# Expert stage: relu kept in its PSUM bank, weighted from there, and another split of the lower parts

## What was changed

ScalarE writes relu back into the PSUM pair that it reads, for the experts 2 to 7 of each half, and VectorE reads it there. Experts 0 and 1 of a half, whose weights lie in PSUM (pctx), keep their relu in SBUF, in one buffer each. The up projection that reuses a PSUM pair now waits for `weighted` where the relu lay in PSUM. VectorE takes piece 1 of the lower part for the steps 3, 5, 7, 9, 11, 13, 14 and 15, before 3 and 6 to 15; GpSimd takes the others.

```diff
-LOWER_BY_DVE = (3, *range(6, NQ * E))
+LOWER_BY_DVE = (*range(3, NQ * E - 1, 2), NQ * E - 2, NQ * E - 1)
...
-        act_r = [sb(f"relu{i}", [P, HC, QC]) for i in range(2)]
+        act_r = [sb(f"relu{i}", [P, HC, QC]) for i in range(SPREAD_PE)]
...
+        def relu_of(n):
+
+            return act_r[n % E] if n % E < SPREAD_PE else sc[n % 2]
...
                 if n >= 2:
-                    pe.wait_ge(s_relu, HC * (n - 1))
+                    if (n - 2) % E < SPREAD_PE:
+                        pe.wait_ge(s_relu, HC * (n - 1))
+                    else:
+                        pe.wait_ge(s_m, HC * (n - 1))
...
                 act.wait_ge(s_up, n + 1)
-                if n >= 2:
-                    act.wait_ge(s_m, HC * (n - 1))
+                if e < SPREAD_PE and n >= E:
+                    act.wait_ge(s_m, HC * (n - E + 1))
                 for k in range(HC):
-                    act.activation(act_r[n % 2][:, k, :], sc[n % 2][:, k, :], ACT.Relu,
+                    act.activation(relu_of(n)[:, k, :], sc[n % 2][:, k, :], ACT.Relu,
...
-                dve.tensor_tensor(act_m[n % HIDS][:, k, :], act_r[n % 2][:, k, :], weight, ALU.mult)\
+                dve.tensor_tensor(act_m[n % HIDS][:, k, :], relu_of(n)[:, k, :], weight, ALU.mult)\
```

## What the kernel has to compute

```python
x = x + gnn(layernorm(x), adj, ...)        # 4 heads, masked softmax over 1024 keys, projection, layer norm
x = x + ffn(layernorm(x), Wg, bg, bias, W1, b1, W2, b2)

def ffn(x, ...):                           # 8 experts, hidden size 256, top 2
    gate_logits = x @ Wg + bg + bias
    topk_vals, topk_idx = top_k(gate_logits, 2)
    combine = (one_hot(topk_idx, 8) * softmax(topk_vals)[..., None]).sum(axis=1)
    h = relu(einsum('td,edh->teh', x, W1) + b1)
    y = einsum('teh,ehd->ted', h, W2) + b2
    return einsum('ted,te->td', y, combine)
```

## Baseline

| what | value |
|---|---|
| time, median of 3 runs | 171.8 us (171.71 to 173.62) |
| profiled execution, span of its slowest core | 170.4 us |
| spans of the 8 cores | 167.7 to 170.4 us |
| busy: TensorE, VectorE, ScalarE, GpSimd | 80%, 84%, 63%, 68% |
| granted TensorE clock, dies 0 and 1 | 0.928, 0.923 |
| relu L786, 128x512, x32 | 20.2 us busy, 685 ns each |
| weighted L1074, relu and spread, x24 | 16.3 us busy, 726 ns each |
| lower part by VectorE L1082, x11 | 14.3 us busy, 1307 ns each |
| lower part by GpSimd L431, x21 | 29.6 us busy, 1425 ns each |

### Profiler output for the unedited kernel

The page is one execution under the profiler, slowest core; times in us unless marked ns, Lnnn a source line. Parts: engine busy times, 40 slices in busy tenths (PEclk is TensorE's granted clock), DMA queues, the critical chain, the costliest instruction groups (busy, mean ns, idle before and its releaser), DMA issues.

```text
span 170.4 us, 2097 instructions; the slowest of 8 cores (167.7 to 170.4 us)
## 1 busy us (share of the span) xinstructions
PE 135.7 (80%) x646; PEld 73.4 (43%) x646; DVE 143.8 (84%) x212; ACT 106.7 (63%) x171; POOL 116.4 (68%) x90
## 2 busy tenths in 40 slices
PE   6359999684595898749886683999798299999992
PEld 6334673121121222213221152777575276778860
DVE  0349899999999997999959969599989964899991
ACT  3124699776158379547698723874594496768751
POOL 7004999689989999868899995074576536244670
PEclk9956999999569699999999999659999879999998
DMA  4799975869600000000000000067000008500001
GB/s 116 133 292 367 349 271 173 218 163 168 209 2 0 4 0 0 0 2 0 0 4 0 0 0 0 6 115 258 0 2 0 0 25 210 196 7 0 0 0 62
DMA packets 6554, 14.28 MB, mean 84 GB/s; under 512 B 752, under 2 KB 1408, under 8 KB 6416
## 3 DMA queue, kind: packets, MB, share of 16 engines
q1 hardware_dynamic: 6256, 13.68, 27.8%
q10 hardware_dynamic: 288, 0.48, 1.6%
HBM read 12.55 MB, written 1.61 MB: 83 GB/s over the span
## 4 chain that ended last, share of the span: by engine, by line
PE 36%; DVE 23%; POOL 12%; DMA 11%; issue 11%; ACT 4%; SPq 1%; DVEq 0%; ACTq 0%; POOLq 0%
PE scores L603 7%; DMA adj<-in_adj 7%; PE scores L486 6%; PE pden L636 5%; PE pden L498 4%; PE pctx L510 4%; DVE probs L881 4%; POOL ctxs L339 4%; DVE weighted L1074 3%; PE pden L639 3%; DMA stack_k<-qk_parts 3%; ACT expd L700 2%; DVE st L908 2%; DMA qk_parts<-k_lo 2%; DVE xall L930 2%
## 5 line engine op out<-in xcount | busy, mean ns | idle before, releaser
L881 DVE SCALAR_TENSOR_TENSOR probs<-expd,adj 128x1024 f32<-128x1024 f32 x32 | 52.6, 1668 | 1.0 <-ACT expd L700 1.0
L431 POOL TENSOR_TENSOR hid_lo<-weighted,hid_hi 128x512 fp32r<-128x512 f32 x21 | 29.6, 1425 | 26.7 <-ACT hid_hi L794 26.7
L700 ACT ACTIVATE expd<-scores 128x1024 f32<-128x1024 f32 x32 | 32.7, 1025 | 12.0 <-PE scores L486 10.8
L486 PE MATMUL scores<-stack_q,stack_k 128*128 128x512 f32 x64 | 24.8, 473 | 2.1 <-DMA stack_k<-qk_parts 1.7
L510 PE MATMUL pctx<-probs,v 128*32 128x512 f32 x128 | 18.2, 641 | 9.8 <-DVE part_ctx L896 9.8
L339 POOL TENSOR_TENSOR ctxs<-ctxs,part_ctx 128x512 f32<-128x512 f32 x14 | 23.4, 1669 | 3.6 <-DVE part_ctx L896 3.2
L786 ACT ACTIVATE relu<-scores,consts 128x512 f32<-128x512 f32 x32 | 20.2, 685 | 5.2 <-PE scores L603 5.1
L486 PEld LDWEIGHTS scores<-stack_q,stack_k 128*128 128x128 f32 x64 | 10.3, 199 | 28.3 <-issue 21.5
L498 PE MATMUL pden<-probs,ones 128*32 128x512 f32 x128 | 18.7, 659 | 3.9 <-DVE probs L881 3.9
L329 POOL TENSOR_SCALAR adj<-adj 128x1024 f32<-128x1024 f32 x8 | 12.9, 1619 | 11.9 <-DVE adj L869 11.8
L794 ACT ACTIVATE hid_hi<-weighted 128x512 fp32r<-128x512 f32 x32 | 18.5, 632 | 0.5 <-PE pden L639 0.4
(11 more groups left out here) (147 smaller groups left out, 221.3 us busy)
## 6 DMA issues: line engine op xcount, KB each, us to landing
adj<-in_adj SPq DMA_DIRECT2D x8, 512.0 KB, 14.3
spread<-comb_rows_dram SPq DMA_DIRECT2D x12, 256.0 KB, 6.1
w_raw<-in_w SPq DMA_DIRECT2D x1, 1024.0 KB, 14.1
stack_k<-qk_parts SPq DMA_DIRECT2D x4, 256.0 KB, 3.8
stack_q<-qk_parts SPq DMA_DIRECT2D x4, 256.0 KB, 5.0
w_raw<-in_w SPq DMA_DIRECT2D x4, 256.0 KB, 8.5
xall<-in_x SPq DMA_DIRECT2D x2, 256.0 KB, 5.9
out_dram<-lnden SPq DMA_DIRECT2D x4, 128.0 KB, 1.8
```

What stands on the lines that cost most here:

```text
L431: pool.tensor_tensor(hid[n % HIDS][1][:, k, :], act_m[n % HIDS][:, k, :], hid[n % HIDS][0][:, k, :].bitcast(F32), ALU.subtract).then_inc(( ...
L486: q = pe.matmul(sc[pair][:, i, :], stack[1][:, h, P * k:P * (k + 1)], stack[0][:, h, QC * qc:QC * (qc + 1)], start=True, stop=True)
L700: act.activation(expd[g % 2][:, 2 * pair:2 * pair + 2, :], sc[pair][:, :, :], ACT.Exp, scale=SCALE)\
L881: dve.scalar_tensor_tensor(out=probs[g % 3][:, heads, :], in0=expd[g % 2][:, heads, :], scalar=LOW, in1=bound[:, qc, k, :].unsqueeze(1).to ...
```

## On the chip

Run time went up by 1.6%.

The kernel after takes 176.0 us (174.7 to 176.2, 4 runs), the kernel before 172.2 us beside it (171.7 to 173.6, 4 runs). The recorded ratio is 1.0155, 95% interval 1.012 to 1.019: slower, within the 2% of the forecast's middle class. The forecast 174.1 us for 171.8 is a ratio of 1.013. The medians of these eight executions alone are 2.2% apart; against the 13 executions of the kernel before that were taken with the experiments (median 173.3 us) the kernel after stands at 1.016, so the recorded ratio is the one used here. The ratios leave out slowed executions, in which one die was over 1% longer than the other at a lower granted clock, or the whole over 1.5% above the fastest of its kernel.

The account below looks back on a forecast made before the run. VectorE was taken to set the pace until about 138.8 us, TensorE from there on. Front loss and returned time sum to +3.5 - 1.1 = +2.4 us on 171.8, forecast 174.1 us, range 171.9 to 176.4.

Parts of the forecast that it names:

- the forecast's middle class: Whole kernel: time within 2% of the kernel before, chance 0.72; faster by over 2% 0.04, slower by over 2% 0.24.
- The slip of x2's transposes: Front of the expert stage: expert 5's up projection waits for expert 3's weighting, so the transposes queued behind slip 2.5 us.
- The choice follows the transposes: Front, after x2's transposes: copy, gates and choice on VectorE follow; comb's end moves from 135.2 to about 137.8 us.
- Expert 7's up projection behind expert 5's weighting, at 1.2 GHz: Before comb's transposes: it waits until 134.65, then takes 2.48 us; the transposes start at 138.6 to 139.0 instead of 135.28.
- The 1.1 us back, since expert 8's up projection then runs at full clock: After comb's transposes: expert 8's up projection takes 1.40 us instead of 2.48, giving back about 1.1 us.
- The rest keeps its length: Remainder of the kernel, beyond the +3.5 and -1.1 us terms: no change in length.
- the prediction's reason on the other side: Strongest opposing case: slip absorbed, clock high through the busier front, lighter VectorE shortens the tail; 171.0 us.
- Nothing from the split and nothing gained by PSUM: Three lower parts leave VectorE where TensorE bounds: no gain; front weighting already takes about 0.62 us a piece: no PSUM gain.

## Review

### Why the prediction was right on the sum, and which of its terms were not

**The main cause.** With relu in PSUM, a bank is free for the next up projection only when VectorE has weighted it. While VectorE is busy with the layer norms of the second half, it weights late, and the up projections of experts 4 and 5 stand at the head of TensorE's in-order queue in front of the transposes of x2 (the layer norm of the second half), on which the gate choice and so the rest of the stage hang. With relu of experts 2 and 3 put back into SBUF, which frees exactly these two up projections, the kernel went from 1.0155 to 0.989 of the kernel before (0.983 to 0.996), and the last down projection, counted from VectorE's residual of the second half (median of the cores), from 61.7 to 58.2 us. The wait alone, with relu in SBUF, cost 1.013 (1.008 to 1.019). The change as a whole is thus a loss of about 3.5 us in the front and a gain of about 0.9 us against before (58.2 for 59.1) that is seen once that loss is gone. The time of that kernel says 1.1%, about 1.8 us, but from two executions, with 0.7 to 2.9 us inside the interval.

The Trainium skill, page "PSUM — Partial Sum Buffer", section "Engine vs sequencer instructions", has matmuls start and complete in program order. The trace agrees: VectorE had x2 ready at 123.3 us, and its transposes began at 126.21, right behind expert 5's up projection.

**The slip of x2's transposes: mechanism right, its first link missed, its size 0.5 us short.** The prediction named only the wait of expert 5's up projection for expert 3's weighting and put it at 2.5 us. Measured were 3.0 (14.3 to 17.3, median of the cores; 2.7 to 4.1 by core). The link it left out comes first: expert 4's up projection waited 4.98 us for expert 2's weighting, and ran at 1.2 GHz after it (2.85 us for 1.40), so that TensorE was late enough for expert 5 by itself. On one core of eight, where expert 4's was made at full clock (1.66 us, behind a gap of 2.24), TensorE did stand once more, 1.15 us for expert 3's weighting, as the prediction has it. Either wait is enough: freeing expert 4's up projection alone gave 1.021 and freeing expert 5's alone 1.017. In the latter kernel the transposes were 1.4 us late on the three cores that kept the clock and 2.9 on the others: about half of the slip is then the fallen clock.

**The choice follows the transposes: right.** The start of the gate choice moved by 2.3 us and the end of comb (the choice's result, the tokens' weights for the experts) by 1.9, for a forecast of 2.6. Of the missing 0.7 us, 0.5 came from the new split: comb ended 0.5 us earlier in the kernel that had the split alone (26.4 for 26.9), and with the wait alone and the old split it ended at 29.3, for 28.8. The prediction had expected nothing from the split and read it wrongly, as three lower parts that leave VectorE, all after expert 5. It is four that leave (steps 6, 8, 10 and 12) and one that comes, that of step 5, which GpSimd had made while VectorE finished the gate choice.

**Expert 7's up projection behind expert 5's weighting, at 1.2 GHz: right, but the down projection behind it was priced at full clock.** It took 2.56 us (1.71 and 0.85) for 1.40, and the up projection ahead of it 2.93 for the 2.48 forecast. Comb's transposes started 4.5 us later, for 3.3 to 3.7 forecast.

**The 1.1 us back, since expert 8's up projection then runs at full clock: right.** It took 1.39 us for 2.48, and the loss of 4.5 us at comb's transposes was 3.4 at its end. The wait of expert 7's up projection is therefore nearly free beside the others: it moves slow matmuls from one side of comb to the other. Freed alone, it left the kernel at 1.016 (1.012 to 1.021); kept, beside experts 4 and 5 freed, it left the end of expert 8's up projection where it was before (30.1 for 30.2).

**"The rest keeps its length": wrong, by 0.8 us in the change's favour.** From the end of expert 8's up projection to the last down projection the kernel took 28.1 us for 28.9. Half of this (22.1 for 22.5 us up to the last up projection) is the slow clock again: before, it reached into down projection 8 on some cores. The kernel with the wait alone, relu in SBUF, had that part too. The other half lies behind the last up projection, 6.0 us for 6.4, and isn't there with the wait alone. Which of PSUM and the new split gives it isn't shown, as no kernel had relu in PSUM with the old split; that the lighter VectorE shortens the tail was the prediction's reason on the other side.

**Nothing from the split and nothing gained by PSUM: both wrong.** The prediction read two undisturbed weightings in the front (0.62 us a piece) and took PSUM to gain nothing. In the second part VectorE and GpSimd work side by side, and a multiply with both operands in SBUF took up to 1776 ns there for a median of 680, in the kernel before; with one operand in PSUM the longest of 24 took 693 ns. With the old split TensorE waited some 0.4 us for a lower part at the end. With the new split but relu in SBUF the multiplies' mean rose to 859 ns, VectorE's lower parts came late, TensorE stood for one of them 1.0 to 1.7 us, the stretch behind the last up projection took 7.9 us for 6.4, and that kernel was at 1.008 (1.004 to 1.012). With the new split and relu in PSUM the stretch took 6.0 us. So the new split costs time with relu in SBUF, and relu in PSUM takes that cost away.

The Trainium skill, page "SBUF — State Buffer", section "Who interferes with whom", says that a VectorE instruction with two SBUF inputs contends with a GpSimd instruction that reads SBUF. The trace agrees: under the new split the longest multiply took 1775 ns with two such inputs and 693 ns with one.

The sum came out near the forecast, a ratio of 1.0155 for 1.013 (176.0 us for 174.1, in the upper part of the range), because its errors were of both signs: a front underestimated by 1.0 us (3.4 for 2.4) and a second part overestimated by 0.8. That they nearly cancelled is luck. (171.8 and 2.4 are 174.2 and not 174.1, which changes nothing.)

What stays open: the slow core of one execution and the others differ by up to 2 us in the marks within one kernel, mostly where TensorE's clock falls or doesn't, and what decides that isn't shown; the shares of single terms are medians of eight cores and no better than some tenths.

### What to carry to other kernels

Keeping a result in its PSUM bank lengthens the time until the bank is free from one consumer to two. What that costs is not read at the bank but in the queue of the engine that refills it: look at what stands behind the refill, and where the second consumer runs late. Here two steps of twelve carried the whole loss, and a mixed form, SBUF where VectorE is late and PSUM elsewhere, with the new split, was faster than either kernel (0.989 of before, from two executions).

### What the runs showed of the hardware that was not expected

A wait costs more than itself where the clock falls: behind 4.98 and 3.19 us of idle TensorE the next up projection took 2.85 and 2.93 us for 1.40, and the granted clock was 0.50 over the 5.9 us from 135.1 on, though TensorE was busy for 5.81 of them. It doesn't fall each time: on another core of the same execution 3.16 us of idle TensorE were followed by an up projection of 1.67 us.

Moving an operand of a VectorE multiply from SBUF to PSUM changed nothing in its undisturbed time (medians of 682 and 679 ns) and cut its longest, beside GpSimd, from 1775 to 693 ns. ScalarE's relu took 659 ns into PSUM and 683 into SBUF in one and the same kernel.
